# A reordered decoder layer: one softmax shift on VectorE, state additions ahead of the gates, expert additions right behind their products

**Profiler page.** The page is one execution under the profiler, slowest core; times in us unless marked ns, Lnnn a source line. Parts: engine busy times, 40 slices in busy tenths (PEclk is TensorE's granted clock), DMA queues, the critical chain, the costliest instruction groups (busy, mean ns, idle before and its releaser), DMA issues.

```text
span 63.9 us, 1316 instructions; the slowest of 8 cores (62.9 to 63.9 us)
## 1 busy us (share of the span) xinstructions
PE 59.1 (93%) x443; PEld 48.1 (75%) x443; DVE 40.0 (63%) x124; ACT 31.6 (49%) x98; POOL 28.5 (45%) x57
## 2 busy tenths in 40 slices
PE   3999999999999999979999999999999999999900
PEld 1378978776898898754868895774699999999900
DVE  4726894999999999687344634263366456654650
ACT  2574479699989960323426641522064443344200
POOL 4693999998959996840000020020006992000000
PEclk9999999999999999999999999999999999999999
DMA  0959998999999933950000000000000000000001
GB/s 0 170 56 221 271 334 168 327 326 225 291 286 304 275 98 53 123 167 0 0 10 0 0 0 0 0 0 0 0 0 10 0 0 0 0 0 0 0 0 41
DMA packets 3674, 6.00 MB, mean 94 GB/s; under 512 B 466, under 2 KB 1236, under 8 KB 3668
## 3 DMA queue, kind: packets, MB, share of 16 engines
q1 hardware_dynamic: 3524, 5.88, 36.2%
q10 hardware_dynamic: 144, 0.05, 0.3%
HBM read 5.86 MB, written 0.07 MB: 93 GB/s over the span
## 4 chain that ended last, share of the span: by engine, by line
PE 89%; DVE 4%; issue 2%; DVEq 0%; POOL 0%; POOLq 0%
PE bank L945 12%; PE bank L598 11%; PE bank L706 10%; PE bank L937 10%; PE bank L713 5%; PE bank L665 4%; PE bank L838 3%; PE bank L858 2%; DVE acc L1179 2%; PE bank L619 2%; PE bank L846 1%; PE bank L634 1%; PE bank L589 1%; PE bank L696 1%; PE bank L769 1%
## 5 line engine op out<-in xcount | busy, mean ns | idle before, releaser
L945 PE MATMUL bank<-x4t,w 128*128 128x128 f32 x64 | 12.2, 278 | 0.0
L937 PE MATMUL bank<-w,hid 128*128 128x128 f32 x64 | 11.9, 276 | 0.0
L576 ACT ACTIVATE hid<-bank,cv 128x128 f32<-128x128 f32 x16 | 5.9, 368 | 10.0 <-PE bank L945 10.0
L945 PEld LDWEIGHTS bank<-x4t,w 128*128 128x128 f32 x64 | 9.6, 192 | 0.4 <-DVE x4t L1166 0.4
L598 PE MATMUL bank<-idle 128*128 128x512 bf16 (+2 forms) x27 | 8.8, 421 | 1.0 <-POOL idle L330 1.0
L1188 DVE TENSOR_SCALAR hid<-bank,cv 128x128 f32<-128x128 f32 x16 | 5.6, 351 | 6.4 <-PE bank L945 6.4
L1076 DVE TENSOR_TENSOR_SCAN hs<-dA,bank 128x512 f32<-128x512 f32 x8 | 9.4, 1211 | 0.1
L937 PEld LDWEIGHTS bank<-w,hid 128*128 128x128 f32 x64 | 9.5, 192 | 0.0
L493 ACT ACTIVATE dA<-bank,negA 128x126 f32<-128x126 f32 x32 | 8.8, 401 | 0.2
L706 PE MATMUL bank<-diag_bn,du_t 128*128 128x256 f32 x28 | 7.3, 389 | 0.0
L706 PEld LDWEIGHTS bank<-diag_bn,du_t 128*128 128x128 f32 x28 | 5.0, 190 | 0.6
(11 more groups left out here) (248 smaller groups left out, 116.3 us busy)
## 6 DMA issues: line engine op xcount, KB each, us to landing
w<-in_W_dram SPq DMA_DIRECT2D x1, 2048.0 KB, 12.9
b2b<-in_b_dram SPq DMA_DIRECT2D x1, 512.0 KB, 6.7
ws<-in_w_self_dram SPq DMA_DIRECT2D x1, 260.0 KB
wm<-in_w_mamba_dram SPq DMA_DIRECT2D x2, 128.0 KB, 4.0
wc<-in_w_cross_dram SPq DMA_DIRECT2D x1, 256.0 KB, 3.9
wm<-in_w_mamba_dram SPq DMA_DIRECT2D x1, 161.0 KB, 4.8
X<-in_x_dram SPq DMA_DIRECT2D x1, 64.0 KB, 2.0
CT<-in_ctx_t_dram SPq DMA_DIRECT2D x1, 64.0 KB, 5.2
```

What stands on the lines that cost most here:

```text
L576: nc.scalar.activation(hid[:, f % 8, :], p_hid[f % 4][:, 0:T], ACT.Relu, bias=col("b1", f)).then_inc(hid_even, 1)
L937: nc.tensor.matmul(p_exp[e % 3][:, 0:D], hid[:, f % 8, :], w2[:, f, :], start=(f % FT == 0), stop=(f % FT == FT - 1)).then_inc(exp_ps, 1)
L945: nc.tensor.matmul(p_hid[f % 4][:, 0:T], w1[:, f // FT, (f % FT) * P:(f % FT + 1) * P], x4t[:, :], start=True, stop=True).then_inc(hid_ps, 1)
```

**Timings so far.**

- time, median of 3 runs: 65.67 us (65.63 to 66.0)
- profiled execution, its own time: 65.61 us
- span of its slowest core / of all cores: 63.9 us / 62.9 to 63.9 us
- TensorE busy (matmul): 59.1 us, 93%
- VectorE, ScalarE, GpSimd busy: 63%, 49%, 45%
- chain that ended last: TensorE / VectorE: 89% / 4%
- granted TensorE clock: 0.994 to 1.000 of full speed

**Computes.**

```python
x = x + mamba(layernorm(x))         # scan over 64 tokens, y = sum over 16 states of C * state
x = x + cross_attention(layernorm(x), ctx)      # block mask, softmax over 64 keys, out @ Wo + bo
x2 = layernorm(x)
def ffn(x):                          # the last block returns its input too
    x = x + (softmax((x @ Wq + bq) @ (x @ Wk + bk).T * scale) @ (x @ Wv + bv)) @ Wo + bo
    gates = softmax(x @ Wg + bg)
    hmid = relu(einsum('bsh,ehd->bsed', x, W1) + b1)        # 8 experts of 512
    eout = einsum('bsed,edh->bseh', hmid, W2) + b2
    return x + einsum('bse,bseh->bsh', gates, eout)
x = x + ffn(x2)
```

**Change tried.**

- VectorE adds the negated maxima to the last quarter's scores and writes `sd`; ScalarE takes the exponential of `sd` in place. TensorE shifts only the first three quarters.
- The additions of steps 2 and 3 on TensorE stand ahead of the products for the gates, of the last spread and of the last injection.
- The products for the cross-attention's output bias (`p_bias`) and for `p_fbias` move from ahead of the query and score products to behind the products with the values; the order around them changes, and the three idle products `ot` go.
- VectorE adds expert e's sum after its tile 4e + 7 (experts 0 and 1 after tiles 11 and 13), and the sum of the experts' biases after tile 21, ahead of expert 4. Behind the last tile only the additions of experts 6 and 7 remain; before, those of the bias and experts 5, 6 and 7.

```diff
--- before.py
+++ after.py
@@ -54,12 +54,13 @@
     FT = W1.shape[2] // P
     TILES = E * FT
     LAG = 3
-    ACC_BIAS = 5
+    BIAS_AT = 21
     RES_AT = 9
-    ADD_AT = 11
+    BIAS_BEFORE = 4
+    ADD_AFTER = {11: 0, 13: 1, **{FT * e + 7: e for e in range(2, E - 1)}}
 
     WARM = {"x": 26, "rs": 2, "xu": 2, "u": 8, "gated": 6,
-            "q": 4, "ov": 14, "ot": 3, "x2": 2, "x2r": 10, "xs": 6, "fprobs": 8, "fpt": 8,
+            "q": 4, "ov": 14, "x2": 2, "x2r": 10, "xs": 6, "fprobs": 8, "fpt": 8,
             "x4t": 7}
     EPS = 1e-5
     DT_MIN, DT_MAX = 0.001, 0.1
@@ -253,6 +254,7 @@
         self_in, cross_in, experts_in, b0_ps, dbu0_ready = semaphores("self_in cross_in experts_in b0_ps dbu0_ready")
         wqc_ps, bg_in, glogits, bias_step, bsum_ready = semaphores("wqc_ps bg_in glogits bias_step bsum_ready")
         acc_biased, derived, less_ps, c0_ps, pt_act = semaphores("acc_biased derived less_ps c0_ps pt_act")
+        shift_dve, = semaphores("shift_dve")
         block = ctx.enter_context(nc.Block())
 
         LESS, FB, CM, NEG_A, HEAD = 1, 2, 3, 4, 5
@@ -541,15 +543,17 @@
             act.wait_ge(wqkt_ps, 1)
             nc.scalar.activation(wqkt[:, :, :], p_wqkt.rearrange("p (i d) -> p i d", i=2), ACT.Copy,
                                  scale=F_ROOT).then_inc(wqkt_ready, 1)
-            for i in range(QUARTERS):
+            for i in range(QUARTERS - 1):
                 act.wait_ge(shift_ps, i + 1)
                 nc.scalar.activation(sd[:, i].rearrange("p h s -> p (h s)"), score(i), ACT.Exp,
                                      scale=X_SCALE).then_inc(probs, 1)
+            act.wait_ge(shift_dve, 1)
+            nc.scalar.activation(sd[:, QUARTERS - 1], sd[:, QUARTERS - 1], ACT.Exp, scale=X_SCALE).then_inc(probs, 1)
             act.wait_ge(probs_t, QUARTERS)
             nc.scalar.activation(pt[:, QUARTERS - 1], quarter_t(QUARTERS - 1), ACT.Copy).then_inc(pt_act, 1)
+            nc.scalar.activation(wvt[:, :], p_wvt, ACT.Copy).then_inc(wvt_ready, 1)
             act.wait_ge(bias_ps, 1)
             nc.scalar.activation(xbias[:, :], p_bias[:, 0:D], ACT.Copy).then_inc(xbias_ready, 1)
-            nc.scalar.activation(wvt[:, :], p_wvt, ACT.Copy).then_inc(wvt_ready, 1)
             nc.scalar.activation(fbias[:, :], p_fbias, ACT.Identity, bias=col("f_bo")).then_inc(fbias_ready, 1)
 
             act.wait_ge(wvo_ps, 1)
@@ -744,15 +748,15 @@
             pe.wait_ge(summed_pool, 2)
             add_state(1, (0,))
             inject(6)
+            pe.wait_ge(summed_pool, 3)
+            add_state(2, (0,))
+            pe.wait_ge(summed_pool, 4)
+            add_state(3, (0,))
             feed_gates()
             pe.wait_ge(cs_ready, 2)
             pe.wait_ge(weighted_dve, 2)
             spread(6)
             inject(7)
-            pe.wait_ge(summed_pool, 3)
-            add_state(2, (0,))
-            pe.wait_ge(summed_pool, 4)
-            add_state(3, (0,))
             pe.wait_ge(summed_pool, 5)
             add_state(4, (0,))
             pe.wait_ge(cs_ready, 3)
@@ -809,8 +813,6 @@
             pe.wait_ge(x1_ready, 1)
             nc.tensor.transpose(p_x2t[:, 0:P], x1[:, :], ident[:, :]).then_inc(x1_t, 1)
             pe.wait_ge(wqc_ready, 1)
-            nc.tensor.matmul(p_bias[:, 0:D], col("x_bv").to_broadcast([P, P]), xwo, start=True, stop=False)
-            nc.tensor.matmul(p_bias[:, 0:D], ones[0:1, :], row_of("x_bo"), start=False, stop=True)
             pe.wait_ge(gx_ready, 1)
             pe.wait_ge(x2t_ready, 1)
             nc.tensor.matmul(p_q[:, 0:T], wqc[:, :], x2t[:, :], start=True, stop=True).then_inc(q_ps, 1)
@@ -830,7 +832,6 @@
                                       start=False, stop=False)
                 last.then_inc(scores, 1)
             nc.tensor.matmul(p_wvt, fwv, cm[:, :], start=True, stop=True)
-            nc.tensor.matmul(p_fbias, fwo, col("f_bv"), start=True, stop=True).then_inc(bias_ps, 1)
 
             def subtract_max(i):
 
@@ -859,30 +860,33 @@
                                                 pt[:, i, q, b * S:(b + 1) * S], vx[:, b, at, :], start=True, stop=True)
                 return last
 
-            for i in range(QUARTERS):
+            for i in range(QUARTERS - 1):
                 subtract_max(i)
             for i in range(QUARTERS):
                 turn_probs(i)
             weigh_values(0)
             weigh_values(1)
-            weigh_values(3)
-            weigh_values(2).then_inc(pv_ps, 1)
-            pe.wait_ge(fbias_ready, 1)
-            nc.tensor.matmul(p_wvo, wvt[:, :], fwo, start=True, stop=True).then_inc(wvo_ps, 1)
+            weigh_values(2)
+            weigh_values(3).then_inc(pv_ps, 1)
+            pe.wait_ge(wvt_ready, 1)
+            nc.tensor.matmul(p_bias[:, 0:D], col("x_bv").to_broadcast([P, P]), xwo, start=True, stop=False)
+            nc.tensor.matmul(p_bias[:, 0:D], ones[0:1, :], row_of("x_bo"), start=False, stop=True)
+            nc.tensor.matmul(p_fbias, fwo, col("f_bv"), start=True, stop=True).then_inc(bias_ps, 1)
+            pe.wait_ge(ov_ready, 1)
+            nc.tensor.transpose(p_ot[:, 0:P], ov[:, :, :], ident[:, :]).then_inc(ov_t, 1)
             pe.wait_ge(wqkt_ready, 1)
             pe.wait_ge(derived, FB)
             nc.tensor.matmul(p_mqk[:, 0:D], wqkt[:, 0], wqkt[:, 1], start=True, stop=True)
+            pe.wait_ge(fbias_ready, 1)
+            nc.tensor.matmul(p_wvo, wvt[:, :], fwo, start=True, stop=True).then_inc(wvo_ps, 1)
+            pe.wait_ge(ot_ready, 1)
+            nc.tensor.matmul(p_cross[:, 0:D], ot[:, :], xwo, start=True, stop=True).then_inc(cross_ps, 1)
             nc.tensor.matmul(p_mqk[:, D:D + 1], wqkt[:, 1], fb[:, 0:1], start=True, stop=True)
             nc.tensor.matmul(p_mqk[:, D + 1:D + 2], wqkt[:, 0], fb[:, 1:2], start=True, stop=True).then_inc(mqk_ps, 1)
-            pe.wait_ge(ov_ready, 1)
-            nc.tensor.transpose(p_ot[:, 0:P], ov[:, :, :], ident[:, :]).then_inc(ov_t, 1)
             pe.wait_ge(wvo_ready, 1)
             for b in range(B):
                 nc.tensor.matmul(p_fs[:, 0:P], side[0:1, b, :], far[0:1, b, :], start=(b == 0), stop=False,
                                  skip_group_check=True)
-            keep_warm("ot", bank[1])
-            pe.wait_ge(ot_ready, 1)
-            nc.tensor.matmul(p_cross[:, 0:D], ot[:, :], xwo, start=True, stop=True).then_inc(cross_ps, 1)
 
 
             nc.tensor.matmul(p_fs[:, 0:P], fb[:, 0:1].to_broadcast([P, P]), fb[:, 1:2].to_broadcast([P, P]),
@@ -1129,6 +1133,10 @@
                 dve.wait_ge(scores, i + 1)
                 nc.vector.tensor_reduce(mx[:, i], score(i).rearrange("p (h s) -> p h s", s=S), AX_X, ALU.max,
                                         negate=True).then_inc(neg_max, 1)
+            dve.wait_ge(neg_max, QUARTERS)
+            nc.vector.tensor_tensor(sd[:, QUARTERS - 1], score(QUARTERS - 1).rearrange("p (h s) -> p h s", s=S),
+                                    mx[:, QUARTERS - 1].unsqueeze(2).to_broadcast([P, HQ, S]),
+                                    ALU.add).then_inc(shift_dve, 1)
             for i in range(QUARTERS - 1):
                 dve.wait_ge(probs_t, i + 1)
                 nc.vector.tensor_copy(pt[:, i], quarter_t(i)).then_inc(pt_dve, 1)
@@ -1167,10 +1175,7 @@
 
             def add_expert(e):
                 dve.wait_ge(exp_ps, FT * (e + 1))
-                if e == ACC_BIAS:
-                    dve.wait_ge(expert, e)
-                    dve.wait_ge(bsum_ready, 1)
-                    nc.vector.tensor_tensor(acc[:, :], acc[:, :], bsum[:, :], ALU.add).then_inc(acc_biased, 1)
+                if e == BIAS_BEFORE:
                     dve.wait_ge(acc_biased, 1)
                 elif e:
                     dve.wait_ge(expert, e)
@@ -1204,10 +1209,13 @@
                     dve.wait_ge(x23_ready, 1)
                     dve.wait_ge(res_ps, 1)
                     nc.vector.tensor_tensor(acc[:, :], x23[:, :], p_res[:, 0:D], ALU.add).then_inc(acc_first, 1)
-                if f >= ADD_AT and (f - ADD_AT) % FT == 0:
-                    add_expert((f - ADD_AT) // FT)
-            for e in range((TILES - 1 - ADD_AT) // FT + 1, E):
-                add_expert(e)
+                if f in ADD_AFTER:
+                    add_expert(ADD_AFTER[f])
+                if f == BIAS_AT:
+                    dve.wait_ge(expert, BIAS_BEFORE)
+                    dve.wait_ge(bsum_ready, 1)
+                    nc.vector.tensor_tensor(acc[:, :], acc[:, :], bsum[:, :], ALU.add).then_inc(acc_biased, 1)
+            add_expert(E - 1)
 
 
 # ---- launch: eight cores, two sequences each; the host only lays the arrays out ----
```

**Outcome.** New time over old: 1.020, so slower.

The kernel took 67.22 us (median of 4 runs, 67.01 to 68.62) against 65.68 us before (4 runs). It became slower, by a ratio of 1.020, 95% interval 1.0145 to 1.0257; whether by more than 2% is not settled. The ratio rests on the two fastest runs (67.01 and 67.02 us), in which neither half of the chip lagged behind the other; that of the medians is 1.023. The cores agree less than before (spans of 62.9 to 63.9 us then).

The account below looks back on a forecast made before the run. The prediction took one dependence chain through recurrence, cross-attention and tail as the bound, so their shares add: 65.67 + 0.2 - 0.4 - 0.55 = 64.9 us, between 64.4 and 65.5 us.

Parts of the forecast that it names:

- the recurrence: End of the recurrence: two additions ahead of the last injection delay the last scan; VectorE's idle time absorbs most, costing about 0.2 us.
- the attention: Cross-attention: query product sooner by about 0.2 us and last quarter's shift on VectorE booked at 0.2 us, together 0.4 us less.
- the entry of nothing: Behind the products with the values: bias products land in the wait for the reciprocal; longer queue behind the output product, nothing booked.
- The query: Cross-attention's query product: without the bias products ahead of it, it starts about 0.2 us sooner.
- The shift on VectorE: Cross-attention scores: fourth shift goes from TensorE to VectorE, 0.5 us there; last exponential still queues on ScalarE; 0.2 us booked.
- The slip: Last scan of the recurrence: starts about 0.7 us later, with 0.54 us of VectorE idle time before y to absorb it.
- The tail: Behind the experts: one addition of about 0.4 us follows the last products instead of three experts' additions, about 0.55 us less.
- The way to slower that the prediction named: Scan's delay comes out whole, 0.9 us, and longer chain holds x2 by 0.4 us: about 66.0 us; slower given 0.08.

**Why the prediction was wrong.**

The prediction was 64.9 us, 0.8 us faster: 0.2 us lost in the recurrence, 0.4 us gained in the attention, 0.55 us gained at the end. The kernel took 67.22 us against 65.68 us, 1.54 us more (1.3 us more in its two fastest runs). About 0.6 us of that is what the parts come to on every core at full clock, costs less gains; the rest, 0.7 to 0.9 us by subtraction, is TensorE's clock on the slowest cores. The step that failed is the entry of nothing for the attention's stretch behind the products with the values, where the bias products were moved: the new order there cost 0.8 us on every core, and the clock fell there. The sum has no term for the clock at all.

**The main cause: a clock that falls behind the products with the values.** In 11 of 32 executions of a core the granted clock fell; on core 2 it went to 0.50 of full at 40 us (1.2 instead of 2.4 GHz), which took 1.29 us: from the reciprocal to the experts' input 10.22 us against 8.93 us on core 1 at full clock. Every run had such a core, and it was the slowest. The time rose by less than one fall, probably because the core that sets it had been no average one before either (63.9 us of 62.9 to 63.9). The fall comes from what was changed in that stretch and not from the other parts. With the bias products, the order behind the values and the idle product there put back, and everything else as changed, no core of 40 fell, and the kernel took 65.87 us against 65.89 us before on the same chip. With the changed order kept, idle products of 6 x 128 columns ahead of the wvo product (the one that folds the self-attention's value and output weights together) were enough: no core of 16 fell. The same kind of fill ahead of the query left 12 falls in 20 on that chip, and ahead of y 9 in 24 on another; putting the state additions of steps 2 and 3 back behind the last injection left 4 in 24; and the shift that moved to VectorE brings no fall by itself. What that stretch had before and lost is an idle product of 3 x 128 columns; what it gained are the bias products and waits for ScalarE between them. Whether the lost one alone would have kept the clock was not tried (the fill was twice as wide), so which of the two matters more stays open. TensorE's busy time does not show it: from 36 to 40 us it was 2.00 and 1.88 us of each 2 us on core 1 before, and 2.00 and 1.87 us with the change both on core 2, which fell, and on core 1, which did not.

The Trainium skill ("TensorE: Matmul & The Clock Gate", Part 1) describes a gate with two levels, 1.2 and 2.4 GHz, set by how busy TensorE has been recently. The trace agrees on the levels (granted 0.50 and 1.00 on core 2), and the runs agree in so far as more work for TensorE in the right stretch, here idle products, held the upper one (no fall in 16 executions); by the profile's busy time alone (2.00 and 1.87 us of each 2 us) the fall could not have been told.

**The order behind the values was booked at nothing and cost 0.8 us.** The prediction said that the bias products land in the wait for the reciprocal, and that the longer queue behind the output product needs no entry. On core 1 before (weight loads left out):

```profile
36.90 0.26 DVE L1137 RECIPROCAL rc<-bank 128x16 f32<-128x16 f32 x1 [0.73 <-PE bank L858]
...
37.70 0.31 PE L878 MATMUL bank<-ident,ov 128*128 128x128 f32 x1
...
38.15 0.34 PE L598 MATMUL bank<-idle 128*128 128x384 bf16 x1
38.39 0.49 PE L885 MATMUL bank<-wc,ot 128*128 128x128 f32 x2
...
38.98 0.29 DVE L1145 TENSOR_TENSOR x<-x1b,bank 128x128 f32<-128x128 f32 x1 [0.65 <-PE bank L885]
...
39.33 0.33 PE L892 MATMUL bank<-ident,x 128*128 128x128 f32 x1
```

With the change, on core 1 at full clock:

```profile
37.32 0.49 PE L872 MATMUL bank<-wc,cv 128*128 128x128 f32 x2
37.44 0.26 DVE L1145 RECIPROCAL rc<-bank 128x16 f32<-128x16 f32 x1 [0.93 <-PE bank L859]
37.73 0.29 DVE L1147 TENSOR_TENSOR ov<-bank,rc 128x128 f32<-128x128 f32 x1
37.74 0.48 PE L873 MATMUL bank<-rw,ones 1*128 1x128 f32 x2
38.15 0.38 PE L874 MATMUL bank<-cv,ws 128*128 128x1 f32 x2
38.40 0.31 PE L876 MATMUL bank<-ident,ov 128*128 128x128 f32 x1
...
38.74 0.26 ACT L557 ACTIVATE fbias<-bank,cv 128x1 f32<-128x1 f32 x1
...
39.05 0.49 PE L881 MATMUL bank<-ws,wvt 128*128 128x128 f32 x2
39.38 0.39 PE L883 MATMUL bank<-wc,ot 128*128 128x128 f32 x2
...
39.87 0.29 DVE L1153 TENSOR_TENSOR x<-x1b,bank 128x128 f32<-128x128 f32 x1 [0.84 <-PE bank L883]
...
40.57 0.27 PE L602 MATMUL bank<-idle 128*128 128x256 bf16 x1
40.68 0.27 PE L896 MATMUL bank<-ident,x 128*128 128x128 f32 x1
```

The three products of the biases (L872 to L874) start at 37.32 us, and the transpose of `ov`, the attention's normalised output, only at 38.40 us, though `ov` was there at 38.02 us. Then wvo (L881) waits for `fbias`, which ScalarE makes only after them, and the output product (L883) stands behind wvo: it starts at 39.38 us though its input was ready at 39.03 us (the copy of `ot`, 38.74 + 0.29 us). At last x2, the input of the self-attention, is there at 39.87 + 0.29 = 40.16 us, and its transpose starts at 40.68 us, behind the rest of TensorE's list. From the reciprocal to that transpose it is 3.24 us against 2.43 us before. More than half of the 0.81 us, 0.46 us, is this last wait: before, the transpose came 0.06 us after x2. With the bias products, the order and the idle product put back it is 2.42 us.

**The query gained 0.03 us, not 0.2 us.** The prediction let the query product start 0.2 us sooner once the bias products were out of its way, and took that for the gain of the chain. From y it starts 0.08 us sooner (3.46 against 3.54 us on core 1), and qt, the scaled query, waits for two products: with the change it waits for the one with the normalisation factor (L820), whose input comes from ScalarE. From y to qt it is 4.35 us against 4.38 us.

**The shift on VectorE gained the 0.2 us booked.** With the last quarter's shift on VectorE as the attention's only change, it is 9.91 us from y to the reciprocal, against 10.10 us before.

**The recurrence cost 0.6 us, not 0.2 us.** The prediction let two additions ahead of the last injection delay the last scan by 0.7 us, and VectorE's idle time ahead of y take up most of it. The slip was right: the last scan starts 1.90 us after the one before instead of 1.13 us, 0.77 us later, and the idle time (0.49 us on core 1) is used up. What was missed is the next link: GpSimd's `kx` (the keys, masked by head) now runs first. The sum `y_last` took 0.70 us instead of 0.42 us, and 0.62 us in all came out at y. On core 1 before:

```profile
25.88 0.43 DVE L1096 TENSOR_TENSOR y_last<-hs 128x256 f32<-128x256 f32 x1
25.94 1.41 POOL L424 TENSOR_TENSOR kx<-kt,head 128x256 f32<-128x256 f32 x2
```

There VectorE came first, and GpSimd's pair took 1.41 us; with the two state additions alone put back it is the same (0.42 and 1.43 us). With the change GpSimd was already at work and took 1.18 us (26.06 us), and VectorE's sum was the longer one, 0.70 us (26.82 us). That the two engines hinder each other is read from these overlaps; no run took `kx` away. The Trainium skill ("GPSIMD Engine Reference", section 1, Specifications) says that GpSimd shares its SBUF interfaces with VectorE, with contention for VectorE instructions that have two SBUF inputs. `y_last` has two, and the rows agree, by 0.28 us.

**The tail gained what was forecast.** With the experts' additions alone changed, cores 0 to 3 took 62.7 us against 63.3 us; from x4t, the experts' input, to the output it is 15.64 us against 16.20 us, 0.56 us where 0.55 us was said.

**The way to slower that the prediction named** is what happened on every core: the scan's delay coming out (0.9 us said, 0.62 us measured) and a longer chain to x2 (0.4 us said, 0.81 us measured). It was given little weight, and the clock was not in it.

**What to carry to other kernels.**

Products that fill a wait of one engine are not free to move: ask what stands behind them in that engine's list, and which copy on another engine they feed that a later product waits for. Idle products that seem to cost time may hold the clock; before one is dropped, count on all cores and in several runs whether the granted clock stays full, since one fallen core of eight sets the time. A change of several parts is best tried part by part: here the tail was worth 0.6 us and the shift 0.2 us, and both were buried.

**What the runs showed of the hardware.**

The fall depends on the execution, not only on the kernel or the core: with idle products put in ahead of the query 1 to 4 of cores 0 to 3 fell from run to run, with idle products ahead of y 0 to 2, on one chip each. On core 2 with the change it came 12 us behind the largest hole in TensorE's work (1.09 us ahead of y) and 9 us behind the next (0.48 us ahead of the query), and filling either did not help, while 0.33 us of idle products near 39 us did. It can last: with idle products ahead of the query one core stood at 0.50 from 39.5 to 46 us.

VectorE's `y_last` and GpSimd's `kx`, which read SBUF at the same time, had two pairs of lengths on all eight cores of nine profiled executions: 0.42 to 0.43 us and 1.36 to 1.44 us where `y_last` started first (24 cores), 0.70 to 0.71 us and 1.18 to 1.19 us where `kx` did (48 cores). The one that came second was the longer one each time.
